# Experts by sorted tokens: indirect transfers and 23 tiles in place of every expert on every token

**Profiler page.** One profiled execution on the slowest core, in us unless ns is written; L12 is line 12 of the kernel. 1 busy time (PEld: TensorE's weight loads), 2 busy tenths in 40 slices (PEclk: granted clock), 3 DMA queues, 4 the chain that ended last, 5 costly groups with the idle time before them and its releaser, 6 DMA issues.

```text
span 2717.4 us, 123668 instructions
## 1 busy us (share of the span) xinstructions
PE 2522.4 (93%) x54125; PEld 1854.8 (68%) x54125; DVE 1865.9 (69%) x3671; ACT 1737.4 (64%) x5252; POOL 1587.5 (58%) x1488
## 2 busy tenths in 40 slices
PE   9868999999999999999999999987699999995998
PEld 8736777777777777777777777764366666664776
DVE  4487888878888888888888887842355555543665
ACT  3226777777777777777777777772344454442786
POOL 1256666666766676667666766510655666621887
PEclk9979999999999999999999999996899999996999
DMA  4013333333333333334333333321212212211000
GB/s 85 13 33 84 79 85 93 88 88 88 96 88 88 84 97 88 85 84 96 87 86 86 89 87 88 80 64 29 65 26 49 46 39 39 39 23 35 24 9 16
DMA packets 219545, 179.68 MB, mean 66 GB/s; under 512 B 132584, under 2 KB 150134, under 8 KB 218878
## 3 DMA queue, kind: packets, MB, share of 16 engines
q1 hardware_dynamic: 219006, 171.77, 26.3%
HBM read 69.41 MB, written 4.75 MB: 27 GB/s over the span
## 4 chain that ended last, share of the span: by engine, by line
PE 71%; DVE 16%; issue 4%; SPq 3%; ACT 2%; DMA 2%; POOL 1%; POOLq 0%; DVEq 0%; ACTq 0%
PE psum L1188 8%; PE psum L1206 5%; PE psum L1214 5%; PE psum L1825 5%; PE psum L1089 5%; PE psum L1804 4%; PE psum L1091 3%; PE psum L1090 3%; PE psum L1810 3%; PE psum L1853 3%; DVE kT L1421 3%; PE psum L1843 3%; PE psum L1165 2%; DVE rotated L1396 2%; PE psum L1196 2%
## 5 line engine op out<-in xcount | busy, mean ns | idle before, releaser
L1333 ACT ACTIVATE p<-p,stat 128x64 f32<-128x64 f32 x1536 | 512.4, 336 | 40.1 <-DVE stat L1468 38.1
L1551 POOL TENSOR_TENSOR p<-p,inverse 128x512 f32<-128x512 f32 x192 | 200.2, 1043 | 469.4 <-DVE inverse L1471 468.4
L1188 PE MATMUL psum<-kT,qT 32*32 32x64 f32 x24576 | 305.6, 223 | 26.2 <-issue 25.0
L1944 DVE TENSOR_REDUCE largest<-psum 128x1 f32<-128x512 f32 x256 | 165.0, 686 | 232.5 <-PE psum L1810 232.5
L1188 PEld LDWEIGHTS psum<-kT,qT 32*32 32x32 f32 x24576 | 264.4, 103 | 75.9 <-issue 75.0
L1396 DVE SCALAR_TENSOR_TENSOR rotated<-psum,scales,rotary 128x512 f32<-128x512 f32 x384 | 271.2, 742 | 26.4 <-ACT sq L1269 26.2
L1333 ACT ACTIVATION_READ_ACCUMULATOR p<-p,stat 128x1 f32 x1536 | 288.6, 188 | 0.0
L1530 POOL TENSOR_TENSOR sq<-sq 128x512 f32<-128x512 f32 x192 | 245.1, 1276 | 46.5 <-ACT sq L1269 46.4
L1269 ACT ACTIVATE sq<-psum 128x512 f32<-128x512 f32 x384 | 212.8, 581 | 68.7 <-PE psum L1119 51.9
L1873 ACT ACTIVATE w_by_key<-psum 128x512 f32<-128x512 f32 x128 | 76.4, 597 | 251.1 <-PE psum L1825 251.1
L1206 PEld LDWEIGHTS psum<-pT,v_win 64*64 64x64 f32 x12288 | 198.1, 135 | 48.4 <-issue 40.8
(11 more groups left out here) (315 smaller groups left out, 6214.7 us busy)
## 6 DMA issues: line engine op xcount, KB each, us to landing
v_win<-v_tok SPq DMA_DIRECT2D x576, 128.0 KB
rnorm_wide<-rnorms SPq DMA_DIRECT2D x384, 64.0 KB, 2.3
v_win<-v_tok SPq DMA_DIRECT2D x336, 64.0 KB
q_rows<-q_rows_all SPq DMA_DIRECT2D x32, 512.0 KB
wqkv<-L_ffn_Wqkv SPq DMA_DIRECT2D x96, 64.0 KB, 2.4
rel_values<-sq SPq DMA_DIRECT2D x256, 4.0 KB
wo<-L_ffn_Wo SPq DMA_DIRECT2D x48, 64.0 KB
wqkv<-L_ffn_Wqkv SPq DMA_DIRECT2D x12, 256.0 KB, 2.9
```

The lines of the kernel that those rows point to most:

```text
L1188: last = PE.e.matmul(psum[WIN * blk:WIN * (blk + 1), f, out], q[rows, g, half, tok:tok + WIN], k[rows, g, half, tok:tok + 2 * WIN], start= ...
L1333: last = A.e.activation(p, p, ACT.Exp, bias=t.stat[:, h, 2 * g + f:2 * g + f + 1], accum_out=t.sum[:, h, g, f:f + 1])
L1551: G.e.tensor_tensor(p, p, t.inv[:, h, :, :].unsqueeze(3).to_broadcast([P, GROUPS_TF, 2, 2 * WIN]), ALU.mult).then_inc(*t.p_scaled.by(m))
L1944: V.e.tensor_reduce(t.mx[n % 4][:, :], psum[:, n % 5, :], AX, ALU.max, negate=True).then_inc(*t.largest.by(n))
```

**Starting point.**

- time, median of 3 runs: 2712.62 us (2710.01 to 2717.32)
- the profiled execution: 2718.75 us
- span of its trace: 2717.4 us
- the expert stage, from its first product (2471.54) to the end: 245.9 us
- busy in the span: TensorE / VectorE / ScalarE / GpSimd: 93% / 69% / 64% / 58%
- the same in the stretch 2540 to 2580 us: 37.05 / 25.45 / 31.23 / 33.20 of 40 us
- granted TensorE clock, 2480 to 2500 us and 2540 to 2580 us: 0.62 and 1.00

**Task.**

```python
h = _layernorm(x, axis=-1) * (1 + cb) + sb
x = x + gb * _L1_ffn_ref(h, L1_ffn_router_w, L1_ffn_expert_fc, L1_ffn_expert_proj)

def _L1_ffn_ref(x, router_w, expert_fc, expert_proj):      # x [4, 512, 128], 8 experts, hidden 512
    logits = jnp.einsum('btd,ed->bte', x, router_w)
    probs = jax.nn.softmax(logits, axis=-1)
    expert_ids = jnp.argmax(probs, axis=-1)
    mask = jax.nn.one_hot(expert_ids, E, dtype=x.dtype)
    h = jnp.einsum('btd,edh->ebth', x, expert_fc)
    h = jnp.square(jax.nn.relu(h))
    out_e = jnp.einsum('ebth,edh->ebtd', h, expert_proj)
    return jnp.einsum('ebtd,bte->btd', out_e, mask)
```

**Patch.** The stage counts the tokens of each expert and gives every token a row in a sorted list, in which each expert begins at a multiple of 128. With 16 chunks and 8 experts, at most 23 tiles of 128 tokens are needed. GpSimd scatters the normalized tokens to this list in memory with 16 indirect transfers. A table in memory holds, for each expert and each partition, the two weight matrices of that partition in one row of 4 KB; `fc` is copied there from memory to memory, `proj` is turned on TensorE first and then stored. For each of the 23 tiles one indirect transfer of GpSimd gathers the 128 rows (512 KB) of the tile's expert. Products are plain float32. The answers go to memory, 16 indirect transfers gather them in the tokens' order, and the gate and `x`, both turned to rows, are applied there. `store_result` as a phase of its own is gone.

```diff
--- before.py
+++ after.py
@@ -62,8 +62,8 @@
-    def __init__(self, nc, name, events, step=1):
-        self.sem, self.start = Signal.LEFT[step].pop() if Signal.LEFT[step] else (nc.alloc_semaphore(name), 0)
+    def __init__(self, nc, name, events, step=1, fresh=False):
+        self.sem, self.start = Signal.LEFT[step].pop() if Signal.LEFT[step] and not fresh else (nc.alloc_semaphore(name), 0)
@@ -156,8 +156,6 @@
-        with ExitStack() as scope:
-            store_result(c, scope)
@@ -2008,148 +2006,210 @@
-WORK = [(e, b) for e in range(NE) for b in range(B)]
-DOWN_LAG = 4
+TILES = NT + NE - 1
+LOADS = [range(i, min(i + 4, TILES)) for i in range(0, TILES, 4)]
+WEIGHTS, UP_LAG, DOWN_LAG = 6, 1, 3
...
+    dram = lambda name, shape: nc.dram_tensor(name, shape, F32, kind="Internal").ap()
+    t.table, t.sorted, t.answers = dram("expert_table", (NE * P, 2 * HD)), dram("sorted_tokens", (TILES * P, P)), dram("sorted_answers", (TILES * P, P))
...
-    SP.e.dma_start(t.rw[:, :], io["L1_ffn_router_w"]).then_inc(*t.router_in.by(0))
-    SP.e.dma_start(t.order[:, :], io["c_first"]).then_inc(*t.router_in.by(1))
+    SP.e.dma_start(t.rw[:, :], io["L1_ffn_router_w"]).then_inc(*t.const_in.by(0))
+    SP.e.dma_start(t.order[:, :], io["c_first"]).then_inc(*t.const_in.by(1))
+    SP.e.dma_start(t.upper[:, :], io["c_upper"][:, 0, :]).then_inc(*t.const_in.by(2))
     for e in range(NE):
-        if e >= 3:
-            SP.wait_ge(*t.fc_low.on(e - 3))
-            SP.wait_ge(*t.pr_turned.on(e - 3))
-        SP.e.dma_start(t.fc[e % 3][:, :], io["L1_ffn_expert_fc"][e]).then_inc(*t.w_in[e % 3].by((e, 0)))
-        SP.e.dma_start(t.pr[e % 3][:, :], io["L1_ffn_expert_proj"][e]).then_inc(*t.w_in[e % 3].by((e, 1)))
-    for w_in in t.w_in:
-        SP.wait_ge(*w_in.all())
-
-
-def split_product(PE, out, w, x, first, last):
-    PE.e.matmul(out, w[0], x[1], start=first, stop=False)
-    PE.e.matmul(out, w[1], x[0], start=False, stop=False)
-    return PE.e.matmul(out, w[0], x[0], start=False, stop=last)
+        SP.e.dma_start(t.pr[:, e, :], io["L1_ffn_expert_proj"][e]).then_inc(*t.pr_in[e].by(0))
+    SP.e.dma_start(t.table[:, 0:HD], io["L1_ffn_expert_fc"].rearrange("e d h -> (e d) h")).then_inc(*t.fc_in.by(0))
+    SP.wait_ge(*t.zeroed.on(0))
+    SP.e.dma_start(t.sorted.rearrange("(t p) d -> p t d", p=P), t.zeros[:, :, :]).then_inc(*t.zero_in.by(0))
+    for e in range(NE):
+        SP.wait_ge(*t.pr_kept[e % 2].on(e))
+        SP.e.dma_start(t.table[e * P:(e + 1) * P, HD:2 * HD], t.prT[:, e, :]).then_inc(*t.pr_out.by(e))
+    SP.wait_ge(*t.scattered.all())
+    for i, tiles in enumerate(LOADS):
+        rows = t.sorted[tiles[0] * P:(tiles[-1] + 1) * P, :].rearrange("(t p) d -> p t d", p=P)
+        SP.e.dma_start(t.xs[:, tiles[0]:tiles[-1] + 1, :], rows).then_inc(*t.xs_in[i].by(0))
+    for n in range(TILES):
+        SP.wait_ge(*t.y_kept.on(n))
+        SP.e.dma_start(t.answers[n * P:(n + 1) * P, :], t.y[n % 4][:, :]).then_inc(*t.y_out[n % 4].by(n))
+    out = io["out"].rearrange("b (c p) d -> p (b c) d", p=P)
+    for b in range(B):
+        SP.wait_ge(*t.added.on(b))
+        SP.e.dma_start(out[:, b * TPB:(b + 1) * TPB, :], t.ytok[:, b * TPB:(b + 1) * TPB, :]).then_inc(*t.stored.by(b))
+    SP.wait_ge(*t.stored.all())
+
+
+def turn_expert(c, t, e):
+    PE = c.PE
+    PE.wait_ge(*t.pr_in[e].on(0))
+    if e >= 2:
+        PE.wait_ge(*t.pr_kept[e % 2].on(e - 2))
+    for j in range(NJ):
+        last = PE.e.transpose(c.psum[:, 4 + e % 2, j * P:(j + 1) * P], t.pr[:, e, j * P:(j + 1) * P], c.ident[:, :])
+    last.then_inc(*t.pr_turned.by(e))
 
 
 def experts_tensor(c, t):
     PE, psum = c.PE, c.psum
-    norm_tensor(c, t.norm)
-    PE.wait_ge(*t.router_in.all())
-    PE.e.transpose(psum[:, 4, 0:NE], t.rw[:, :], c.ident[0:NE, 0:NE]).then_inc(*t.rw_turned.by(0))
+
+    def between():
+        PE.wait_ge(*t.const_in.all())
+        PE.e.transpose(psum[:, 7, 0:NE], t.rw[:, :], c.ident[0:NE, 0:NE]).then_inc(*t.rw_turned.by(0))
+        for e in range(NE):
+            turn_expert(c, t, e)
+
+    norm_tensor(c, t.norm, None, between)
...
+    counts_tensor(c, t)
+    for b in range(B):
+        last = PE.e.matmul(psum[:, 7, b * P:(b + 1) * P], c.gate[:, 1, 1, b:b + 1].to_broadcast([P, P]), c.ident[:, :], start=True, stop=True)
+    last.then_inc(*t.gate_out.by(0))
+    for b in range(B):
+        PE.wait_ge(*t.h_kept.on(b))
+        for k in range(TPB):
+            last = PE.e.transpose(psum[:, b, k * P:(k + 1) * P], c.xT[:, b, k * P:(k + 1) * P], c.ident[:, :])
+        last.then_inc(*t.x_turned.by(b))
+    PE.wait_ge(*t.x_kept.all())
+    PE.wait_ge(*t.placed.on(0))
+    for r in range(TILES + DOWN_LAG):
+        if r < TILES:
+            PE.wait_ge(*t.xs_in[r // 4].on(0))
+            if r >= 2:
+                PE.wait_ge(*t.kept.on(r - 2))
+            PE.e.transpose(psum[:, r % 2, 0:P], t.xs[:, r, :], c.ident[:, :]).then_inc(*t.turned.by(r))
+        n = r - UP_LAG
+        if 0 <= n < TILES:
+            w = t.w[n % WEIGHTS]
+            PE.wait_ge(*t.w_in[n % WEIGHTS].on(n))
+            PE.wait_ge(*t.kept.on(n))
+            if n >= 2:
+                PE.wait_ge(*t.relued.on(n - 2))
+            for j in range(NJ):
+                last = PE.e.matmul(psum[:, 2 + n % 2, j * P:(j + 1) * P], w[:, j * P:(j + 1) * P], t.xsT[n % 3][:, :], start=True, stop=True)
+            last.then_inc(*t.upped.by(n))
+        n = r - DOWN_LAG
+        if n >= 0:
+            w = t.w[n % WEIGHTS]
+            PE.wait_ge(*t.squared.on(n))
+            if n >= 2:
+                PE.wait_ge(*t.y_kept.on(n - 2))
+            for j in range(NJ):
+                last = PE.e.matmul(psum[:, 4 + n % 2, 0:P], t.square[n % 3][:, j, :], w[:, HD + j * P:HD + (j + 1) * P], start=(j == 0), stop=(j == NJ - 1))
+            last.then_inc(*t.downed.by(n))
+
+
+def counts_tensor(c, t):
+
+    PE, ps = c.PE, c.psum[:, 4, 0:NT * NE]
+    PE.e.matmul(c.psum[:, 6, 0:NT * NE], t.all_ones[:, :], t.chosen[:, :, :].rearrange("p m e -> p (m e)"), start=True, stop=True)
+    PE.e.matmul(ps, t.before[:, :], t.chosen[:, :, :].rearrange("p m e -> p (m e)"), start=True, stop=False)
+    for m in range(NT - 1):
+        later = NT - 1 - m
+        picks = t.chosen[:, m:m + 1, :].to_broadcast([P, later, NE])
+        last = PE.e.matmul(ps[:, (m + 1) * NE:].rearrange("p (m e) -> p m e", e=NE), t.all_ones[:, :], picks, start=False, stop=(m == NT - 2))
+    last.then_inc(*t.counted.by(0))
...
+        if r < TILES:
+            A.wait_ge(*t.turned.on(r))
+            if r >= 3:
+                A.wait_ge(*t.upped.on(r - 3))
+            A.e.activation(t.xsT[r % 3][:, :], psum[:, r % 2, 0:P], ACT.Copy).then_inc(*t.kept.by(r))
+        n = r - UP_LAG
+        if 0 <= n < TILES:
+            A.wait_ge(*t.relued.on(n))
+            if n >= 3:
+                A.wait_ge(*t.downed.on(n - 3))
+            A.e.activation(t.square[n % 3][:, :, :].rearrange("p j k -> p (j k)"), t.relu[n % 3][:, :], ACT.Square).then_inc(*t.squared.by(n))
+        n = r - DOWN_LAG
+        if n >= 0:
+            A.wait_ge(*t.downed.on(n))
+            if n >= 4:
+                A.wait_ge(*t.y_out[n % 4].on(n - 4))
+            A.e.activation(t.y[n % 4][:, :], psum[:, 4 + n % 2, 0:P], ACT.Copy).then_inc(*t.y_kept.by(n))
...
+    places_vector(c, t)
+    for n in range(TILES):
+        V.wait_ge(*t.upped.on(n))
+        if n >= 3:
+            V.wait_ge(*t.squared.on(n - 3))
+        V.e.tensor_scalar(t.relu[n % 3][:, :], psum[:, 2 + n % 2, :], 0.0, None, ALU.max).then_inc(*t.relued.by(n))
+    V.wait_ge(*t.gate_kept.on(0))
+    V.wait_ge(*t.x_kept.all())
+    for b in range(B):
+        y = t.ytok[:, b * TPB:(b + 1) * TPB, :]
+        V.wait_ge(*t.gathered[b].all())
+        V.e.tensor_tensor(y, y, t.gates[:, b:b + 1, :].to_broadcast([P, TPB, P]), ALU.mult).then_inc(*t.gated.by(b))
+        V.wait_ge(*t.gated.on(b))
+        V.e.tensor_tensor(y, y, t.xtok[:, b * TPB:(b + 1) * TPB, :], ALU.add).then_inc(*t.added.by(b))
+
+
+def places_vector(c, t):
+
+    V, own, psum = c.V, c.v_own, c.psum
+
+    def then(instruction):
+        instruction.then_inc(*own.up())
+        V.wait_ge(*own.now())
+
+    by_expert = [P, NE, NT + 1]
+    V.wait_ge(*t.counted.on(0))
+    V.wait_ge(*t.numbered.on(0))
+    then(V.e.tensor_reduce(t.count[:, :], psum[:, 6, 0:NT * NE].rearrange("p (m e) -> p e m", e=NE), AX, ALU.add))
+    then(V.e.tensor_tensor(t.more[:, :, :], t.count[:, :].unsqueeze(2).to_broadcast(by_expert), t.steps[:, :].unsqueeze(1).to_broadcast(by_expert), ALU.is_gt))
+    then(V.e.tensor_reduce(t.tiles[:, :], t.more[:, :, :], AX, ALU.add))
+    then(V.e.tensor_tensor(t.ends[:, :, :], t.up_to[:, :, :], t.tiles[:, :].unsqueeze(1).to_broadcast([P, NE, NE]), ALU.mult))
+    then(V.e.tensor_reduce(t.end[:, :], t.ends[:, :, :], AX, ALU.add))
+    then(V.e.tensor_tensor(t.first[:, :], t.end[:, :], t.tiles[:, :], ALU.subtract))
+    counts = psum[:, 4, 0:NT * NE].rearrange("p (m e) -> p m e", e=NE)
```

(133 more changed lines are left out.)

41 lines of the change are left out of this document (2 added, 39 removed).

**Effect.** Change in run time: -3.6%.

| | before | after |
|---|---|---|
| time, median | 2712.85 us (4 runs, 2710.01 to 2717.32) | 2613.76 us (4 runs, 2611.61 to 2618.29) |
| ratio, 95% interval | | 0.9635 (0.9616 to 0.9655) |
| span of the profiled execution | 2717.4 us | 2609.9 us |
| expert stage, first product to end | 245.9 us | 142.2 us |

The kernel is 99 us faster. The spans differ by 107.5 us, of which only 103.7 belong to the expert stage: the stages ahead of it, which the change leaves alone, ended at 2471.5 us in one trace and at 2467.75 in the other. Over all traces of this study that point lies between 2459.4 and 2473.7.

What follows compares the result with a forecast made beforehand. It took GpSimd's subtraction as fullest in the 205 us loop, which goes; places near 2518, tiles from 2544, 76 us to 2620, then 6, 21 and 9 us give 2656, 61 less; predicted 2655 us, range 2622 to 2705.

Steps and rivals of the forecast that it cites:

- GpSimd's subtraction of the squares: Old expert loop: GpSimd's subtraction for the two-part squares, 1.30 us of each 1.6 us step, called the fullest engine.
- A tile at 3.3 us: Tile loop: 512 KB gathered in 2.8 us, nine small products 2.6 us; taken as 3.3 us a tile, 76 us.
- 189 GB/s for the speed of transfers: Table copy and tile gathers: rate of the busiest slice, giving 40 us for 7.5 MB and 2.8 us for 512 KB.
- nine products at 292 ns each: Tile loop: nine small products take 2.6 us at the low clock, where the lighter load may keep TensorE.
- The head, first product to known places, at 46.5 us: Before the scatters: 32 weight transposes add about 11 us, steps after the choice about 8; places known near 2518.
- Sixteen scatters, 21 us; landing and reload, 5 us: Between known places and tiles: scatters at 1.3 us issue each, then landing and reload; tiles start near 2544.
- The estimate of 1.3 us for an indirect transfer: GpSimd's issue of one indirect transfer, taken from its 128x512 operation because no row had such a transfer.
- The end at 36 us: After the tiles: pipeline end and store 6 us, sixteen answer gathers 21, landing, two additions and output 9.
- The way to the other side: Indirect transfers at 6 us a weight tile, 2.5 for each other: 62 and 38 us more, 2756 us; slower had 0.12.

**Why the prediction was right or wrong.**

The prediction gave 2655 us with a range of 2622 to 2705, and the kernel took 2613.76. The direction was right, and so was its source, that the loop over every expert goes. What held that loop and how large the gain is were not: it saw 61 us where 99 were measured. By stretches of the expert stage:

| stretch | forecast | measured |
|---|---|---|
| first product to the known places | 46.5 us | 34.4 us |
| scatters, landing, reload | 26 us | 27.2 us |
| 23 tiles | 76 us | 51.4 us |
| last product to the end | 36 us | 29.2 us |
| stage | 184.5 us | 142.2 us |

**The main cause of the measured gain.** The loop that ran every expert on every token took 205.2 us, 193 of them with TensorE busy: 768 partial products of 512 columns, one each 0.23 us, are 177 us. The change does 23 tiles of eight float32 products of 128 columns, 1.78 us a tile, 41 us. The gain is in the number of columns: 2,048 tokens times 8 experts are 16,384, and 23 tiles of 128 are 2,944, 5.6 times fewer. A single column did not get cheaper: 128 of them took 0.17 us as three partial products (0.69 us for 512) and 0.22 us as a float32 product. The loop fell to 51.4 us, by 154; the sorting gave 50 back. That TensorE was what held the old loop was tested: with GpSimd's subtractions of the squares left out of the old kernel its loop took 204.4 us, the same; with one of three partial products left out it took 191.5, and there GpSimd's subtractions held half of its chain of waits.

**"GpSimd's subtraction is the fullest engine."** Wrong. GpSimd was busy 171 us of the 205, TensorE 193. The forecast didn't suffer, since the whole loop goes, but it would mislead on a change that only relieves GpSimd: leaving out its subtractions of the squares brought the loop 0.8 us.

**A tile at 3.3 us.** This is the step that failed most, by 24.6 us: a tile took 2.24 us. It came from two readings, both on the same side. The first took 189 GB/s for the speed of transfers. That was the busiest slice of a stage that moved 5.7 MB in 277 us; a slice of 6.9 us that is only partly filled tells what was asked for, not what the engines can do. The same trace in slices of 0.25 us shows 336 to 402 GB/s from 2476 to 2478 us, so the rate could have been read before the change. The loop of the change ran at 270 GB/s on average and its fullest slices at 408; with ten weight buffers in place of six 392 to 425 GB/s held for 20 us. The second priced nine products at 292 ns each, called that the low clock, and expected TensorE to stay there for lack of work. The 292 ns are how long one transpose is under way, and the next one starts before it ends; the 32 transposes of that row kept TensorE busy for 5.3 us, 0.17 us each. Most of them ran at full clock. Of the kernel before, four transposes at a granted 0.50 and four at 1.00:

```profile
2499.41 1.12 PE L2091 MATMUL psum<-ident,pr 128*128 128x128 f32 x4 [2.07 <-DVE chosen L2165]
...
2522.31 0.60 PE L2091 MATMUL psum<-ident,pr 128*128 128x128 f32 x4
```

And TensorE did not stay at the low clock: it was busy 48.5 of 51.4 us, and the granted clock rose from 0.78 in the first 10.7 us of the loop to 1.00 in the rest. An undisturbed tile took 1.9 us.

Behind the products a second limit stands close: without refills of weights the tiles took 46.9 us, with all refills and half of the products 49.4, and with both in full 51.4. A refill can start only when its buffer's last product is done. In the kernel after, the refill of the eighth tile and the product that waited for it:

```profile
2539.16 1.00 POOL L2296 DMA_INDIRECT tile_weights<-expert_table,weight_row_i  x1 [0.89 <-PE psum L2150]
...
2545.66 1.16 PE L2141 MATMUL psum<-sorted_xT,tile_weights 128*128 128x128 f32 x8 [1.48 <-DMA tile_weights<-expert_table,weight_row_i]
```

That refill was issued at 2539.16 us and would have been needed at 2544.0, 4.9 us later; refills land 5.5 us after their issue in the median, this one took 6.5, and TensorE stood still for 1.5.

**The head, first product to known places, at 46.5 us.** Too long by 12. The forecast added 11 us for the 32 transposes of the second weight matrix. Leaving them out of the changed kernel showed that they cost 3.2: of the 8.4 us that they take, 2.5 lie beside the norm's square root on VectorE, and the clock is up behind them, so that the 32 products that spread the root over the partitions took 3.8 us in place of 6.5. A further gain over the old kernel was not forecast: the router's products no longer wait for the whole norm. They ended 4.3 us after the spread and not 8.2, partly by starting 1.9 us sooner, partly by the clock (4.5 us in place of 6.4). Ahead of the root 1.9 us were lost, at a granted 0.66 in place of 0.83. In sum the choice came 1.3 us later than before. Behind the choice, counting and placing took 5.5 us where 8 were forecast.

**Sixteen scatters, 21 us; landing and reload, 5 us.** Right: 20.4 us from the first scatter to the end of the last, 5.7 to the first tile, and 1.1 ahead of them. The estimate of 1.3 us for an indirect transfer, taken from another GpSimd operation for lack of a row, met the 1.28 to 1.31 us of the trace by luck. Landing took 2.2 us in the median for a scatter of 64 KB, where 2.3 were estimated, and 2.6 for a gather of 64 KB.

The Trainium skill, "DMA: Bandwidth & Descriptors", section "Anatomy of one DMA — SWDGE (gpsimd) path", fits a transfer issued by GpSimd with 2.0 us plus the bytes at 436 GB/s. That makes, as an estimate from that page of the Trainium skill, 2.15 us for 64 KB, and the trace agrees with 2.2 for a scatter, while a gather took 2.6; it makes 3.2 us for 512 KB, where the trace has 5.5 with several in flight, so the measurement decides there. The section "Bandwidth" of the same page of the Trainium skill measured 425 GB/s for a long transfer, which the fullest slice with ten weight buffers, 425, bears out.

**The end at 36 us.** It was 29.2. The pipeline's end and the last store took 2.8 us and not 6, the sixteen gathers 20.9 as forecast, and landing, additions and output 5.5 in place of 9, because three quarters of the output had already been stored behind earlier gathers.

**The way to the other side**, indirect transfers far below the direct rate, did not come: with gathered weights under way the engines moved up to 408 GB/s, where the direct transfers that fill the table moved 366 to 382.
